# Old values put position by partition through DRAM scratch and 512-byte loads, where two transposes and two copies did it

## The diff under test

The old values of both tiles are no longer transposed. Once a tile of `vg` has been patched, SyncE stores it whole (1 MB) to a scratch tensor in DRAM and loads it back with four DMAs of 16 partitions each, in pieces of 512 bytes (one position of one sequence), into `v2`, which is now a tile of its own with all 32 sequences. `vT` holds only the 48 last positions of each sequence. The list `turns` loses the kinds `v` of tiles 0 and 1 and `main`; TensorE waits for the eight loads ahead of its first product with `v2`.

```diff
+        whole_v = nc.dram_tensor("whole_v", (2, P, ROW), F32, kind="Internal").ap()
...
-        vT = sb("vT", [P, B // 2, PAIRW])
+        vT = sb("vT", [P, B // 2, P])
+        v2 = sb("v2", [P, B, P])
...
-        v2 = vg[:, 0:2, :].rearrange("p a n -> p (a n)").rearrange("p (n d) -> p n d", d=2 * P)
...
         turns = [(kind, 2, q) for kind in "vk" for q in range(4)] + [("tail", 0, q) for q in range(4)]
-        turns += [("v", tile, q) for tile in range(2) for q in range(4)]
         turns += [("q", q // 2, q % 2) for q in range(4)]
-        mains = [("main", 0, q) for q in range(NPAIR // 2)]
         keys = [("k", tile, q) for tile in range(2) for q in range(4)]
-        turns += keys[:4] + mains[:4] + keys[4:]
+        turns += keys
         early = len(turns)
-        turns += mains[4:]
-        bank_of = [u % 8 for u in range(early)] + [3, 6, 7, 5]
-        dve_kinds = {"q": (0, 2), "k": (0, 2), "main": (0, 2, 4, 6)}
+        bank_of = [u % 8 for u in range(early)]
+        dve_kinds = {"q": (0, 2), "k": (0, 2)}
...
             sp.dma_start(scratch_k, kg[0:NENT, 2, :]).then_inc(stored_k, 16)
+            for tile in range(2):
+                sp.wait_ge(patched_v[tile], 16)
+                sp.dma_start(whole_v[tile], vg[:, tile, :]).then_inc(whole_v_stored[tile], 16)
+                sp.wait_ge(whole_v_stored[tile], 16)
+                for quad in range(4):
+                    at = BLOCK * (4 * tile + quad)
+                    sp.dma_start(v2[at:at + BLOCK, :, :], whole_v[tile, B * quad:B * quad + B, :].rearrange("b (o d) -> o b d", o=BLOCK)).then_inc(spread_v[tile], 16)
...
-            nc.gpsimd.memset(vT[:, :, NPOS:SECOND], 0.0).then_inc(zeroed, 1)
+            nc.gpsimd.memset(vT[:, :, TAIL:64], 0.0).then_inc(zeroed, 1)
...
-                else:
-                    if q == 0:
-                        pe.wait_ge(*took(last("v", 1)))
-                    for i in range(4):
-                        at = (SECOND + TAIL) * (i % 2)
-                        ins = t.transpose(bank[:, P * i:P * i + P], vT[:, 2 * q + i // 2, at:at + P], ident)
...
                 pe.wait_ge(p_odd_ready, n + 1)
+                if n == 0:
+                    pe.wait_ge(spread_v[0], 64)
+                    pe.wait_ge(spread_v[1], 64)
...
-                        t.matmul(PB[q, 6 + i, col:col + 64], v2[:, n, P * i + HD * g:P * i + HD * g + HD], main[:, i, g],
+                        t.matmul(PB[q, 6 + i, col:col + 64], v2[:, 2 * n + i, q], main[:, i, g],
                                  start=True, stop=False, tile_position=(0, HD * g))
...
-                if n == 0:
-                    for u in range(early, len(turns)):
-                        turn(u)
```

More of the change, by code:

```diff
@@ L222, in build @@
         stored_out = sem("stored_out")
+        whole_v_stored = [sem(f"whole_v_stored{i}") for i in range(2)]
+        spread_v = [sem(f"spread_v{i}") for i in range(2)]
         dve_done, pool_done = sem("dve_done"), sem("pool_done")
@@ L277, in copy_turned @@
                 return copy(v2t[0:TAILS, 4 * q:4 * q + 4, :].rearrange("p n d -> p (n d)"), bank[0:TAILS, :])
-            if kind == "main":
-                return copy(v2[:, 2 * q:2 * q + 2, :].rearrange("p n d -> p (n d)"), bank)
             if kind == "q":
@@ L291, in copy_turned @@
                 else:
-                    dst = vT[:, :, SECOND * odd + at:SECOND * odd + at + nj * BLOCK]
+                    dst = vT[:, :, 64 * odd:64 * odd + nj * BLOCK]
                 ins = copy(dst.rearrange("p b (j o) -> p o j b", o=BLOCK)[:, 4 * q:4 * q + 4], src[:, :, :, odd::2])
@@ L716, in _ @@
                     row_min(2 * n + 1)
-                    if n == 0:
-                        take_turned(range(early, len(turns)))
                     if n < NPAIR - 1:
@@ L938, in turn @@
                     for i in range(4):
-                        ins = t.transpose(bank[0:TAILS, P * i:P * i + P], vT[:, 4 * q + i, P:P + TAILS], ident)
-                else:
-                    if q == 0:
-                        pe.wait_ge(*took(last("v", 1)))
-                    for i in range(4):
-                        at = (SECOND + TAIL) * (i % 2)
-                        ins = t.transpose(bank[:, P * i:P * i + P], vT[:, 2 * q + i // 2, at:at + P], ident)
+                        ins = t.transpose(bank[0:TAILS, P * i:P * i + P], vT[:, 4 * q + i, 0:TAILS], ident)
                 ins.then_inc(turned, 1)
@@ L1012, in _ @@
                     scores(2 * n)
-                if n == 2:
-                    for u in range(early, len(turns)):
-                        pe.wait_ge(*took(u))
                 if 2 <= n < NPAIR + 2:
```

## The computation

```python
# B, T, D = 32, 32, 256; H, G, HD = 8, 4, 32; BLOCK = 16; WINDOW = 128; NBLK = 257
q = rope(rms(x @ Wq.T)); k = rope(rms(x @ Wk.T)); v = x @ Wv.T
k_blocks = k_blocks.at[blk, :, off, :].set(k)
v_blocks = v_blocks.at[blk, :, off, :].set(v)
k_all, v_all = k_blocks[block_tables], v_blocks[block_tables]
scores = einsum("bghtd,bgsd->bghts", q, k_all) * SCALE
allowed = (kpos <= pos) & (kpos > pos - WINDOW)
p = softmax(where(allowed, scores, -inf))
o = einsum("bghts,bgsd->bghtd", p, v_all)
x = x + o @ Wo.T
x = x + (einsum("bct,bcd->bdt", x, weights[subjects]) + bias)
```

## Baseline

| | |
|---|---|
| median of 3 executions | 141.09 us (140.75 to 143.22) |
| span of the profiled execution | 138.5 us |
| busy: PE, DVE, ACT, POOL | 110.0, 110.5, 85.8, 86.3 us |
| mean granted TensorE clock | 0.971 of full speed |
| DMA | 12.38 MB in 5631 packets |

### Profiler output for the unedited kernel

The page is one execution under the profiler, slowest core; times in us unless marked ns, Lnnn a source line. Parts: engine busy times, 40 slices in busy tenths (PEclk is TensorE's granted clock), DMA queues, the critical chain, the costliest instruction groups (busy, mean ns, idle before and its releaser), DMA issues.

```text
span 138.5 us, 3227 instructions
## 1 busy us (share of the span) xinstructions
PE 110.0 (79%) x1118; PEld 93.4 (67%) x1118; DVE 110.5 (80%) x371; ACT 85.8 (62%) x263; POOL 86.3 (62%) x100
## 2 busy tenths in 40 slices
PE   0029999999299754579495699999999999999962
PEld 0029888998299743477394578787877777777630
DVE  0399968999999992999659999898989888887321
ACT  0409638805705999999875768575757576767310
POOL 8927889979979999989814776444443434345200
PEclk9999999999959999999959999999999999999998
DMA  2977999990704510110000000000100002000211
GB/s 56 301 273 261 245 227 357 414 414 24 227 0 118 163 50 2 47 50 0 0 5 0 0 2 5 0 0 5 55 23 7 0 0 80 0 5 0 76 43 38
DMA packets 5631, 12.38 MB, mean 89 GB/s; under 512 B 1694, under 2 KB 4126, under 8 KB 4638
## 3 DMA queue, kind: packets, MB, share of 16 engines
q0 software_dynamic: 1376, 6.44, 14.2%
q1 hardware_dynamic: 3760, 4.87, 11.2%
q10 hardware_dynamic: 480, 0.87, 1.7%
HBM read 13.08 MB, written 2.62 MB: 113 GB/s over the span
## 4 chain that ended last, share of the span: by engine, by line
PE 48%; DVE 27%; POOL 8%; issue 7%; ACT 5%; DMA 3%; ACTq 0%; POOLq 0%; DVEq 0%
PE PB L957 14%; PE PB L988 6%; PE PB L992 6%; PE PB L1002 5%; PE PB L968 5%; PE PB L847 4%; DVE qb L283 4%; POOL qsw L427 4%; DMA ints<-in_kv_lens 3%; DVE wbd L575 3%; DVE kT L293 3%; ACT xboth L742 3%; PE PB L1008 2%; PE PB L972 2%; DVE qsw L606 2%
## 5 line engine op out<-in xcount | busy, mean ns | idle before, releaser
L459 POOL TENSOR_TENSOR xboth<-xboth,rden 128x352 f32<-128x352 f32 x32 | 24.1, 772 | 32.7 <-DVE rden L687 32.6
L799 ACT ACTIVATE xboth<-kg,low 128x176 f32<-128x176 f32 x64 | 27.5, 438 | 2.1 <-DVE low L682 2.1
L957 PE MATMUL PB<-kT,qb 128*128 128x176 f32 x128 | 25.7, 328 | 2.0 <-DVE kT L293 2.0
L682 DVE CUSTOM_DVE_ANT_0 kg<-PB,mask 128x176 f32<-128x176 f32 x64 | 19.0, 336 | 5.5 <-PE PB L957 5.5
L957 PEld LDWEIGHTS PB<-kT,qb 128*128 128x128 f32 x128 | 19.3, 192 | 3.4 <-DVE kT L293 2.2
L807 ACT COPY xboth<-PB 128x256 f32<-128x256 f32 x16 | 6.0, 372 | 18.4 <-PE PB L972 18.4
L668 DVE SCALAR_TENSOR_TENSOR mask<-C,lower,far 128x176 f32<-128x176 f32 x32 | 13.7, 427 | 1.1
L293 ACT COPY vT<-PB 128x256 f32<-128x256 f32 (+1 forms) x24 | 10.2, 633 | 5.7 <-PE PB L928 5.7
L799 ACT ACTIVATION_READ_ACCUMULATOR xboth<-kg,low 128x1 f32 x64 | 12.4, 194 | 0.0
L988 PE MATMUL PB<-xboth,vg 128*32 128x64 f32 x256 | 10.2, 231 | 1.5 <-DVE xboth L694 0.9
L841 PE MATMUL PB<-qsw,xn 128*128 128x128 f32 x16 | 3.6, 423 | 9.5 <-DVE qsw L486 9.5
(11 more groups left out here) (178 smaller groups left out, 281.1 us busy)
## 6 DMA issues: line engine op xcount, KB each, us to landing
xn<-in_x SPq DMA_DIRECT2D x2, 512.0 KB, 6.9
scratch_v<-vg SPq DMA_DIRECT2D x1, 768.0 KB, 4.3
scratch_k<-kg SPq DMA_DIRECT2D x1, 768.0 KB, 4.3
out<-xn SPq DMA_DIRECT2D x3, 256.0 KB, 2.2
C<-in_shape_const ACTq DMA_DIRECT2D x1, 704.0 KB, 9.2
wT<-in_w_qkvT SPq DMA_DIRECT2D x1, 512.0 KB, 9.9
woT<-in_w_oT SPq DMA_DIRECT2D x1, 256.0 KB, 9.8
out<-xn SPq DMA_DIRECT2D x2, 128.0 KB, 2.5
```

The source lines that it names most:

```text
L459: nc.gpsimd.tensor_tensor(pr, pr, rden[:, 2 * n + i, :].unsqueeze(2).broadcast_to([P, GSZ, NPOS]), ALU.mult).then_inc(normed, 1)
L682: v.tensor_tensor_reduce(masked[:, b % 4, h, :], PB[:, b % 3, h * NPOS:(h + 1) * NPOS], mask[:, b % 4, :], 1.0, 3e38, ALU.add, ALU.min, lo ...
L799: a.activation(prob[:, b // 2 % 3, h, SECOND * (b % 2):SECOND * (b % 2) + NPOS], masked[:, b % 4, h, :], ACT.Exp, scale=-1.0, bias=low[:, ...
L957: ins = t.matmul(PB[:, b % 3, NPOS * h:NPOS * h + NPOS], qb[:, b, h, :], kT[:, b, :], start=True, stop=True)
```

## Forecast, written ahead of the run

Copies out of PSUM, through VectorE's copies of qb and kT, were taken as the bound where the change acts, not TensorE. Savings of 0.79 and 2.56 us, less 0.2: 141.09 - 3.2 = 137.9 us, range 136.8 to 144.0.

## On the chip

Change in run time: +1.5%.

| | before | after |
|---|---|---|
| median of 4 executions | 142.16 us | 143.15 us (142.55 to 144.89) |
| ratio after / before | | 1.0153, 95% interval 1.0109 to 1.0197 |
| span of the profiled execution (its own time) | 138.5 us | 140.7 us (142.55) |
| busy PE, DVE, ACT, POOL | 110.0, 110.5, 85.8, 86.3 us | 104.7, 109.0, 77.0, 86.3 us |
| mean granted TensorE clock | 0.971 | 0.911 |

The ratio compares undisturbed executions only, so it isn't the quotient of the two medians. The kernel is about 1.5% slower: less than the 2% that would be called slower, but clear of the measurement's noise. Every compute engine but GpSimd has less to do, and the end still moves back by 2.2 us of span.

What follows compares the result with a forecast made beforehand.

Steps and rivals of the forecast that it cites:

- The sum of what is removed: Savings from 64 removed transposes and their copies: two pieces on the path, 0.79 and 2.56 us, together 3.35 us.
- 0.79 us of copies: VectorE's copies to vg between two batches of kT copies, taken to lie on the path: 0.79 us saved.
- 2.56 us of the loop's first round: VectorE ends row minima at about 70.54, reaches the next mask at 73.10, behind late transposes and copies: 2.56 us saved.
- 0.2 for the clock: Allowance of 0.2 us, taken off the saving, for slower transposes on a less busy TensorE.
- the first 32 transposes: Removed transposes that run while queries are still being roped; removing them was to give nothing.
- The timetable of the values: From about 45.5 us: tile 0 in place at 61, tile 1's store at 65, its loads at about 74 to 75.
- 5 were reckoned: Store of 1 MB per tile: about 5 us, reckoned from a 768 KB store landing in 4.3 us.
- The prediction's way to a slower kernel: Loads cost more, TensorE waits for values; at 100 ns a piece about 145 us; slower by over 2%: chance 0.28.
- 66 ns for a piece: Loads in 512-byte pieces: 66 ns each, so 2048 pieces a tile take 8.4 us, some 10 with the landing.

## Looking back

### Why the prediction was wrong

**The main cause.** The value traffic held up another, small transfer on the chain: the patch of the old keys, an indirect DMA of GpSimd. Its landing went from 4.5 us after the issue to 10.5 (median of two), and the transposes of the old keys began 5.85 us later. With the store and the loads left out alone, that delay is gone, the first product with values starts at 76.02 us and not at 81.00, and the kernel takes 137.48 us, 0.9814 of before, where with them it is 1.0153.

**The sum of what is removed: right in total.** The prediction took 0.79 us of copies and 2.56 us of the loop's first round, 3.35 in all, less 0.2 for the clock. Without the traffic the span is 2.8 us shorter and the median 3.3 us lower (140.80 to 137.48; by the interval of the ratio, 1.1 to 4.1 us). The parts came out less even: 0.96 us ahead of the scores and 1.79 in the loop's first round, where the granted clock stood at 0.50 and 20 score matmuls took 6.20 us and not 3.22. In the changed kernel the same round, at the full clock, was 3.06 us shorter than before. Also right: the first 32 transposes were worth nothing in themselves, for they stood beside the roping of the queries, whose own transposes began at 56.04 us, and at 56.05 before. But they had kept TensorE at work: without them it did nothing from 48.1 us on, and the clock was at 0.50 by 52.

**The timetable of the values: right in its times.** It had tile 0 in place at 61 us, tile 1's store at 65 and its loads at 74 to 75. In the trace the first loads run until about 61, SyncE sees the second store landed at 65.25, and the DMA engines fall quiet between 75 and 76, 5 us before the first product, which itself had come later. It had the transfers in turn, though. The second store was issued at 53.81, beside the first tile's loads, and took 11.4 us, where 5 were reckoned.

**The step that failed: the traffic was held against its own deadline only.** The prediction's way to a slower kernel was that TensorE waits for the values. It never did in the changed kernel. It waited 5.99 us for keys. GpSimd issues their patch at 54.8, amid SyncE's value traffic, which runs from 44.3 to 75 us. In five runs the first key patch landed when the value transfers issued ahead of it ended or within about 1 us:

- in the changed kernel TensorE had the keys at 65.67, and the second store had landed by 65.25;
- with extra transposes to keep TensorE busy, 66.92 and 66.67;
- with the second store held back until the keys were patched, 63.45, as the loads in front ran dry at about 63;
- with loads over 64 partitions and a slow store, 61.59, where that store had landed by 61.28;
- with such loads and the store in four parts, 63.17, as the second store ran out, landed by 64.19.

The Trainium skill (DMA: Bandwidth & Descriptors, "Issuing engines are not separate DMA queues") says that DMAs of all issuing engines run on the same 16 DMA engines and interleave; the patch's 4.5 to 10.5 us agrees. The Trainium skill (DMA: Bandwidth & Descriptors, "Queues, rings and completion order") says that a DMA's semaphore increment lands only after all earlier writes of its DMA engine, across its queues. That would make the signal, not the data, the late part; no run here tells the two apart. Plain lack of room on the 16 engines is not needed for the delay: beside the slow store the share of busy DMA engines was 0.24 to 0.41, and a value patch still took 11.9 us.

That the measured 143.15 us lies inside the predicted range of 136.8 to 144.0 is luck: the range reached that far for a wait for values, which did not occur.

**A term mis-sized: the clock.** The prediction gave 0.2 us to slower transposes, from no row. TensorE did nothing from 48.1 to 56.0 and again from 59.7 to 65.7, the granted clock fell to 0.50, the 1.2 GHz level, and the 32 transposes of old keys took 6.49 us, where before they took 1.94 and 2.02. They now stood on the chain, since the patch was late. With TensorE kept busy by useless transposes the stretch from the first key transpose to the first product shrank from 15.33 to 12.65 us: 2.7 us. What the clock costs without the traffic was not measured apart. With 64 useless transposes added to the kernel without traffic the span went only from 135.7 to 135.4 us, but the clock still fell to 0.50, later in the loop's first round.

**The rate of the loads.** The prediction's 66 ns for a piece came from a mean over all packets of the queue. At 115 GB/s, 1 MB takes 1048576 / 115000 = 9.1 us, so 9.1 x 16 / 2048 = 71 ns a piece: close, but not a property of the piece. With loads over 64 partitions the same pieces ran at 176 to 200 GB/s, and with the store in four parts that kernel took 140.61 us, ratio 1.003. The order of the rows in DRAM changed together with the partitions, and the two were not tried apart. The Trainium skill (SBUF — State Buffer, "Door 1: The DMA port swizzle") gives 4 ports and 104 GB/s measured at 1 MiB for partitions 0..15, and 8 ports and 196 GB/s for 0..63; the 98 to 125 GB/s of the loads of 16 partitions and the 193 of those of 64 agree.

**How it adds up.** The transposes of the old keys begin 5.85 us late. From there to the scores it takes 7.68 us, 0.56 less than before, though 2.7 more than with TensorE kept busy; so the scores begin 5.29 us late. The shorter first round of the loop gives back 3.06, in part because the clock, at 0.50 from 70 to 72 in the kernel before, is at 1.00 in it now; at the first product 2.23 us are lost, and 2.2 at the end. The traffic and its consequences cost 140.7 - 135.7 = 5.0 us of span, and the removed work gains 2.8.

### What to carry to other kernels

When work moves from compute engines to DMA, list every other transfer that is in flight in the same stretch, above all the small ones that something waits for, and charge them with the new traffic; it isn't enough that the new transfer meets its own deadline. Before concluding that small pieces are slow, try loads over more partitions: 64 for 16 went with 193 GB/s for 115 here. Look at the leading dimension of a DMA's access too, which at 4 left a store at 98 GB/s. And an idle TensorE isn't free if the next transposes are on the chain: with work taken off it and its next input late, its clock was low just when it was needed, at a price of 2.7 us.

### What the runs showed of the hardware

- A store of 1 MB in one DMA whose access in DRAM led with a dimension of 4 ran at 98 GB/s with a DMA share of 0.23; from 128 rows in the plain layout, with nothing beside it, it landed in 3.9 us. The Trainium skill (DMA: Bandwidth & Descriptors, "Why a DMA increments its semaphore by 16 and not by 1") says that the number of DMA engines is the largest up to 16 that divides the slowest dimensions of both sides, here 4; the share of 0.23 agrees.
- A small indirect DMA of GpSimd that landed in 4.5 us with little beside it took 6.8 beside a 1 MB store, 10.75 beside loads and a store, and 11.9 beside the store that ran at a DMA share of 0.24 to 0.41.
- A wait of 3.40 us for values at the start of the loop left TensorE at the 1.2 GHz level, and the step to the second pair's product took 5.13 us where it took 3.34 without the wait.
- Four stores of 256 KB took SyncE 3.54 us to issue where one of 1 MB took 0.34.
